# Order of the three-term down products and place of the wait for the low factors, in both expert stages of a two-layer decoder

### What does this kernel compute?

```python
# stage C (layer 0)
gu = x @ wgu
gate, up = jnp.split(gu, 2, axis=-1)
act = jax.nn.silu(gate) * up
out = act @ wd
acc = acc + we[:, None] * out          # over all experts

# stage F (layer 1)
gu = x @ gate_up_proj[e].T
gate, up = (gu[:, :I_MOE], gu[:, I_MOE:])
cur = jax.nn.silu(gate) * up @ down_proj[e].T
out = out + cur * combine[:, e:e + 1]  # over all experts
out = out + jax.nn.sigmoid(x @ shared_gate_w.T) * shared
```

### What does the change do?

The loop over the terms becomes the outer one and the loop over the output halves the inner one, so that successive matmuls write the two PSUM banks in turn. The wait for the low factors, which stood ahead of all six products, stands ahead of the fifth; ahead of the first stands a wait for the high factors. The six products of a half and what they count up are the same.

```diff
             def down(x, u, t):
                 if t == 0:
                     pe.wait_ge(S("m_wl"), nm(L, 2, x * 2 + 2))
-                pe.wait_ge(S("al"), nh(L, x * 2 + t + 1))
-                for m in range(C):
-                    for i, (w, x_) in enumerate(((wh, ah), (wl, ah), (wh, al))):
+                pe.wait_ge(S("ah"), nh(L, x * 2 + t + 1))
+                for i, (w, x_) in enumerate(((wh, ah), (wl, ah), (wh, al))):
+                    if i == 2:
+                        pe.wait_ge(S("al"), nh(L, x * 2 + t + 1))
+                    for m in range(C):
                         mm = pe.matmul(Y[:, 2 * m + t, :], w[u][:, (4 + m) * P:(5 + m) * P],
                                        x_[t][:, :], start=(first(x) and i == 0), stop=False, skip_group_check=True)
                 mm.then_inc(S("m_down"), 1)
```

### What does the profiler show before the change?

The page is one execution under the profiler, slowest core; times in us unless marked ns, Lnnn a source line. Parts: engine busy times, 40 slices in busy tenths (PEclk is TensorE's granted clock), DMA queues, the critical chain, the costliest instruction groups (busy, mean ns, idle before and its releaser), DMA issues. The chain is left out here.

```text
span 997.3 us, 18763 instructions
## 1 busy us (share of the span) xinstructions
PE 953.6 (96%) x6147; PEld 754.6 (76%) x6147; DVE 635.7 (64%) x1474; ACT 443.1 (44%) x862; POOL 311.9 (31%) x514
## 2 busy tenths in 40 slices
PE   6999999999999999999999999988999998999994
PEld 5788887688888888888887855667877775888883
DVE  3676777655655555555556666688778845555555
ACT  4777886432233322222222223326767773333321
POOL 1133123244444444444446303210000015344430
PEclk9999999999999999999999999999999998999997
DMA  8000000256433333333333000011111111655501
GB/s 280 23 17 18 2 2 1 57 156 185 144 133 120 112 113 109 112 111 112 112 111 103 21 0 11 6 36 36 31 37 33 32 66 25 134 145 111 112 19 42
DMA packets 37423, 75.55 MB, mean 76 GB/s; under 512 B 7121, under 2 KB 18365, under 8 KB 37222
## 3 DMA queue, kind: packets, MB, share of 16 engines
q1 hardware_dynamic: 37074, 74.53, 26.3%
q0 software_dynamic: 288, 0.23, 0.2%
HBM read 67.57 MB, written 2.40 MB: 70 GB/s over the span
## 5 line engine op out<-in xcount | busy, mean ns | idle before, releaser
L1059 PE MATMUL ps<-shared 128*128 128x512 f32 x1560 | 380.1, 393 | 0.6 <-POOL shared L2112 0.5
L1059 PEld LDWEIGHTS ps<-shared 128*128 128x128 f32 x1560 | 293.9, 189 | 66.7 <-issue 5.0
L1483 ACT ACTIVATE shared<-pT 128x512 fp32r<-128x512 f32 x130 | 82.2, 632 | 286.5 <-DVE pT L1910 286.5
L2110 POOL CAST shared<-wraw 128x512 fp32r<-128x512 f32 (+1 forms) x130 | 91.3, 703 | 298.0 <-PE ps L1085 275.4
L1913 DVE TENSOR_TENSOR al<-pT,shared 128x512 fp32r<-128x512 f32 x130 | 120.4, 926 | 92.4 <-ACT shared L1483 92.4
L1902 DVE TENSOR_TENSOR e<-e,ps 128x512 f32<-128x512 f32 x130 | 89.4, 688 | 124.4 <-PE ps L1059 120.2
L1085 PE MATMUL ps<-shared 128*128 128x512 f32 x520 | 162.0, 393 | 0.3 <-DVE al L1913 0.2
L2112 POOL TENSOR_TENSOR shared<-wraw,shared 128x512 fp32r<-128x512 f32 (+1 forms) x130 | 133.5, 1027 | 10.4
L1085 PEld LDWEIGHTS ps<-shared 128*128 128x128 f32 x520 | 97.5, 188 | 22.4 <-DVE al L1913 1.2
L1477 ACT ACTIVATE e<-ps 128x512 f32<-128x512 f32 x130 | 77.7, 598 | 77.3 <-PE ps L1059 77.3
L1910 DVE TENSOR_TENSOR pT<-e,kbd 128x512 f32<-128x512 f32 x130 | 100.0, 769 | 7.1
(11 more groups left out here) (228 smaller groups left out, 1376.7 us busy)
## 6 DMA issues: line engine op xcount, KB each, us to landing
kbd<-combine_C SPq DMA_DIRECT2D x46, 512.0 KB
wraw<-in_C_w SPq DMA_DIRECT2D x48, 384.0 KB, 8.2
kbd<-combine_F SPq DMA_DIRECT2D x15, 512.0 KB
wraw<-in_F_w SPq DMA_DIRECT2D x17, 384.0 KB, 7.0
kbd<-kbd SPq DMA_DIRECT2D x96, 32.0 KB, 1.9
kT<-kbd SPq DMA_DIRECT2D x48, 32.0 KB, 1.8
c_ctx_t<-in_ctx_t SPq DMA_DIRECT2D x1, 1024.0 KB, 9.2
out<-c_x_rows SPq DMA_DIRECT2D x2, 512.0 KB, 2.9
```

The lines of the kernel that those rows point to most:

```text
L1059: mm = pe.matmul(GU[t][s], w[u][:, (c * 2 + s) * P:(c * 2 + s + 1) * P], xx[:, c, t * HALF:(t + 1) * HALF], start=(i == 0), stop=(i == 5))
L1483: act.activation(ah[t][:, :], a2[t], ACT.Copy).then_inc(S("ah"), 1)
L2110: pool.tensor_copy(wh[u][:, lo:hi], wraw[k][:, lo:hi]).then_inc(S("m_wh"), 1)
```

### How fast was the old version?

| | |
|---|---|
| median of 3 runs | 999.08 us (995.08 to 999.41) |
| profiled execution | 999.09 us, span 997.3 us |
| granted TensorE clock, mean | 0.991 |
| TensorE matmul busy | 953.6 us (96%) |
| VectorE busy | 635.7 us (64%) |
| ScalarE busy | 443.1 us (44%) |
| GpSimd busy | 311.9 us (31%) |
| L1059, gate and up: 1560 matmuls | 380.1 us busy, 0.6 us idle before |
| L1085, down: 520 and 260 matmuls | 162.0 and 102.2 us busy, 0.3 and 0.0 us idle before |

### What was predicted before the run?

Both expert stages were taken as bound by TensorE, paced by the distance between matmuls; with the loop unchanged, only the stalls at the stage ends go: 999.08 - 0.7 = 998.4 us, between 993.5 and 1003.0.

### What happened to the run time?

Run time stayed within half a per cent, down by 0.23%.

| | before | after |
|---|---|---|
| median | 999.01 us (995.08 to 1000.61, 21 runs) | 996.12 us (993.70 to 998.87, 21 runs) |
| ratio | | 0.9977, 95% interval 0.9968 to 0.9985 |
| span of the profiled execution | 997.3 us | 996.3 us |
| granted TensorE clock, mean | 0.991 | 0.990 |

A forecast was written before the change was run, and what follows sets the result against it.

The forecast's parts named there:

- a change of PSUM bank might cost 15 ns: Six down products: four more bank changes in each of 130 sets add 7.8 us, about 1006 us; chance of slower 0.14.
- the reverse: Down products: if writing one bank repeatedly is what costs, alternation gains an amount similar to 7.8 us; chance of faster 0.12.
- The stage ends: Last down set of stages C and F: the later wait removes a 0.36 us stall in F, about 0.7 us in all.
- The wait inside the loop was free: Loop, TensorE: an added wait should cost nothing, since the existing one ahead of six products leaves the distance at 230 ns.
- I expect the 4.11 us of a half to stay: Loop, twelve gate and up plus six down products: pace unchanged at 4.11 us, as count, shapes and weight loads stay.

### Why was the prediction right in its outcome and wrong in one term?

**What made the kernel faster.** The two down products of a set that read the low factors delay the products behind them, and the new order puts these two side by side, where the delay is smaller: 19 ns instead of 33 in each half of a block. Of the measured 2.3 us (ratio 0.9977, interval 0.9968 to 0.9985), about 1.7 us come from the order of the six products and about 0.6 us from the later wait. In the loops of both stages TensorE takes 4113 ns for a half of a block (twelve gate and up products, six down products) before and 4100 ns after; 13 ns x 130 halves are 1.7 us. With the new order and the old wait a half took 4100 ns as well, and with the old order and the new waits it took 4113 ns. This split rests on the distances in the traces: the times of those two kernels, 2.5 us (1.0 to 4.0) and 1.4 us (0.3 to 2.5) faster than before, are too wide to give it.

**Why the order counts.** A product whose moving factors lie in the low factors' tile starts like any other, but products behind it come later. Of 18 products in a half, those without such a neighbour stand 226.7 ns apart. Before, a low-factor product stood third and sixth; averaged over the halves of stage C that took 4113 ns, the distance behind the third was 236 ns and the one behind that 241, the next two, the one right behind the sixth among them, were a little shorter than usual (224 and 226), and the first three distances of the next half were 229, 233 and 231 ns: 33 ns over the usual distance in a half. After, the two stand side by side at 236 and 235 ns, the next distance is 229, and the excess is 19 ns: the slowing of products further behind is nearly gone. A pair side by side costs about as much elsewhere in the set: with the high and the low factors in each other's tiles the first and second products and the fourth and fifth were such pairs, each at 236, 235 and 229 ns, 20 ns a pair. Why a second such product right behind the first ends the slowing is not shown.

**Not the banks.** It was said that a change of PSUM bank might cost 15 ns and make the kernel 7.8 us slower, or the reverse might make it faster by as much. Neither holds. After the change four products in a row alternate the banks and stand 227 ns apart, like the gate and up products that stay in one bank. With the banks in turn but the low-factor products apart a half took 4113 ns; with the low-factor products together and fewer bank changes, 4100 ns. The 15 ns that were read as the price of a bank change came from the low-factor product just ahead of it, behind which products start later.

**The stage ends were right.** It was expected that the last set of each stage starts without the stall for the low factors and saves 0.7 us. For the last two sets of stage F the distance between them fell from 0.59 to 0.23 us, in stage C from 0.51 to 0.23: 0.64 us in all. The wait inside the loop was free before and after, as forecast: with the order of either kernel, its place did not change the time of a half.

**The step that failed** was "I expect the 4.11 us of a half to stay", on the ground that count, shapes and weight loads stay. That term of the sum was set to nothing and measured 1.7 us, so the forecast gain of 0.7 us lies outside the measured 1.5 to 3.2. The likeliest time of 998.4 us was 2.3 us above the measured 996.12. The range of 993.5 to 1003.0 held because it was wide enough for an effect that the sum did not have, not because the sum was right. The rows held the hint: six down products took 1.38 us and six gate and up products 1.365. That difference was put down to the bank, without the distances of the six products one by one.

**Why the tile is slow.** It is where the factors lie and not what they are: with the high and low factors in each other's tiles it was the products of the high factors that delayed what follows, and a half took 4120 ns. By the sizes of the tiles that the kernel allocates ahead of it, the separate tile starts 64 bytes past a multiple of 128 in each partition, while the high factors and the tokens start on a multiple of 128. With 64 bytes of padding ahead of it, and nothing else changed in the kernel before, a half took 4093 ns, and the kernel was 0.41% faster (interval 0.25 to 0.56%): 4.1 us, of which the 20 ns a half explain 2.6. The Trainium skill's "SBUF — State Buffer", in the section "Operand start alignment", asks of a start only that it be a multiple of the element's size, and says that this is about legality and was not timed; the start here keeps that rule and still costs time. The 7 ns that each low-factor product keeps after the padding were not traced to a cause. No other starts were tried; that it is the multiple of 128 that counts, and not another property of these two addresses, is therefore not shown. The padding and the new order were not tried together.

### What carries over to other kernels?

Where TensorE is busy throughout, the count and shape of matmuls do not fix the pace: compare the distances between starts, product by product, and look for the operand that the late starts go with. Here two products that disturb their successors were cheaper side by side (19 ns) than apart (33 ns), and it is worth asking first where their tile starts, since 64 bytes of padding took more off a half (20 ns) than the reordering (13 ns). A wait that costs nothing in the loop can still be worth moving for the places where the loop drains.

### What did the hardware show that was not expected?

Moving the tile of a moving operand by 64 bytes in SBUF, from 64 bytes off a multiple of 128 onto one, changed the distances between 512-column matmuls: 236 ns behind such a product, with the slowing carried into products further behind (241 ns for the next), against 234 ns and no carry-over with the start on the multiple, where the usual distance is 227 ns. A change of PSUM bank from matmul to matmul had no cost that shows at 1 ns: 227 ns with the two banks in turn and 227 ns within one.
